# Layer 1's bias add placed behind the first masks of two attention steps, two layer norms handed to ScalarE, and layer 1's attention weights split in six pieces

## The diff under test

Four things are changed. In layer 1, GpSimd adds the output bias to the residual stream (one instruction per half, 128 x 1024) behind the first mask of steps 1 and 2, no longer behind the last mask of steps 0 and 1. The norm of layer 1's attention for the first half (`l == 2`, units 20 and 21) and that of layer 1's feed-forward for the second half (`l == 3`, fourth unit) are computed by ScalarE as `rstd * x + shift`, with `shift = -mean * rstd` made by VectorE in one small instruction; before, VectorE computed them as `(x - mean) * rstd`. Layer 1's attention weights (QKV and output projection) are split in six pieces behind units 7 to 12 (four of 2 x 192 columns, two of 2 x 128), where they were split in two behind units 13 and 14. The waits follow these moves.

```diff
         def weight_piece(n):
-            if n < 2:
-                cols = (slice(0, GW), slice(GW, 3 * DM))[n]
-                return [w[:, :, cols] for w in WQKV], stage_qkv[:, :, cols]
-            dst, src = ((WO, stage_wo), (WQKV, stage_qkv), (WO, stage_wo))[n - 2]
-            return [w[:, :, :] for w in dst], src[:, :, :]
+            if n == 2 or n >= 7:
+                cols = slice(0, DM) if n == 2 else slice(P * (n - 7), P * (n - 6))
+                return [w[:, :, cols] for w in WO], stage_wo[:, :, cols]
+            cols = slice(GW, 3 * DM) if n == 1 else slice(GW * max(n - 3, 0), GW * (max(n - 3, 0) + 1))
+            return [w[:, :, cols] for w in WQKV], stage_qkv[:, :, cols]
...
             def norm_to_features(l, half, c):
-                pe.wait_ge(normed if l % 2 == half else normed_pool, l + 1)
+                if l % 2 != half:
+                    pe.wait_ge(normed_pool, l + 1)
+                elif l < 2:
+                    pe.wait_ge(normed, l + 1)
+                else:
+                    pe.wait_ge(normed_act, l - 1)
                 to_features(half, c, norm_bank(l, half, c))
...
+            def shift(l, half):
+
+                tiles = slice(TPB * half, TPB * (half + 1))
+                dve.wait_ge(rstd_ready, 2 * l + half + 1)
+                dve.scalar_tensor_tensor(SHIFT[:, tiles], MV[:, tiles, 0], -1.0, RSTD[:, tiles], ALU.mult,
+                                         ALU.mult).then_inc(shift_ready, 1)
+
             def normalise(l, half):
...
-            def second_batch_chain(layer, k, norm_at, last):
+            def second_batch_chain(layer, k, last):
...
-                if k == norm_at - 1:
+                if k == 3:
                     root(2 * layer + 1, 1)
-                if k == norm_at:
-                    normalise(2 * layer + 1, 1)
+                    if layer:
+                        shift(3, 1)
+                if k == 4 and layer == 0:
+                    normalise(1, 1)
...
                 if n == 19:
                     variances(0)
                     root(2, 0)
-                if n == 20:
-                    normalise(2, 0)
+                    shift(2, 0)
...
                 hidden(n)
-                second_batch_chain(1, n - FFN_FROM, 3, 4)
+                second_batch_chain(1, n - FFN_FROM, 4)
...
+            def normalise(l, t):
+
+                act.wait_ge(shift_ready, l - 1)
+                ins = act.activation(XN[:, t, :], X[:, t, :], ACT.Identity, bias=SHIFT[:, t:t + 1],
+                                     scale=RSTD[:, t:t + 1])
+                if t % TPB == TPB - 1:
+                    ins.then_inc(normed_act, 1)
...
                 if n == 19:
                     root(2, 0)
+                if n in (20, 21):
+                    for j in range(2):
+                        normalise(2, 2 * (n - 20) + j)
...
-                if n == 13:
-                    split_weights(3)
-                if n == 14:
-                    split_weights(4)
+                if 7 <= n < 13:
+                    split_weights(n - 4)
...
                 if n == FFN_FROM + 2:
                     root(3, 1)
+                if n == FFN_FROM + 3:
+                    for t in tiles_of(1):
+                        normalise(3, t)
                 second_batch_chain(1, n - FFN_FROM, 4)
...
                 if layer and in_layer(c, 0):
                     mask_probs(m, 0)
+                    if c in (1, 2):
+                        add_bias(layer, c - 1)
                     if c == 6:
                         normalise(2 * layer + 1, 0)
                     mask_probs(m, 1)
...
-                if c in (0, 1):
+                if layer == 0 and c in (0, 1):
                     add_bias(layer, c)
...
-                if n == 13:
-                    split_weights(3)
-                if n == 14:
-                    split_weights(4)
+                if 7 <= n < 13:
+                    split_weights(n - 4)
```

More of the change, by code:

```diff
@@ L147, in two_layers @@
         RSTD = sb("rstd", [P, TILES])
+        SHIFT = sb("shift", [P, TILES])
         stage_w = [sb(f"stage_w{s}", [P, WCOLS]) for s in range(2)]
@@ L190, in two_layers @@
         rstd_ready, normed, normed_pool = sem("rstd_ready"), sem("normed"), sem("normed_pool")
+        shift_ready, normed_act = sem("shift_ready"), sem("normed_act")
         xT_ready, xT_hi_done, xT_lo_done = sem("xT_ready"), sem("xT_hi_done"), sem("xT_lo_done")
@@ L358, in project_out @@
                     features_there(context_fill(layer, half, 1) + 1)
-                    pe.wait_ge(wsplit_lo, 2 * layer + 2)
+                    pe.wait_ge(wsplit_lo, 8 if layer else 2)
                 for j in range(2):
@@ L375, in project @@
                     else:
-                        pe.wait_ge(wsplit_lo, 3 if layer else 1)
+                        pe.wait_ge(wsplit_lo, 6 if layer else 1)
                 if unit == 1 and j == 0 and i:
@@ L1046, in _ @@
                     add_down(n - 2)
-                second_batch_chain(0, n, 4, 6)
+                second_batch_chain(0, n, 6)
                 if 10 <= n < 16:
@@ L1181, in split_weights @@
                 (hi, _), src = weight_piece(n)
-                if n != 1:
-                    s, count = ((wqkv_in, 16), None, (wo_in, 16), (wqkv_in, 32), (wo_in, 32))[n]
-                    act.wait_ge(s, count)
+                if n in (0, 3):
+                    act.wait_ge(wqkv_in, 32 if n else 16)
+                if n in (2, 7):
+                    act.wait_ge(wo_in, 16 if n == 2 else 32)
                 if n == 3:
                     act.wait_ge(qkv_ready, 2 * GROUPS)
-                if n == 4:
+                if n == 7:
                     act.wait_ge(proj_out_ready, 4)
@@ L1385, in add_bias @@
                 else:
-                    pool.wait_ge(normed, 2 * layer + 1)
+                    pool.wait_ge(normed_act if layer else normed, 1)
                 own = X[:, TPB * half:TPB * (half + 1), :]
```

## The program it belongs to

```python
x = x + attention_rope(layernorm(x))           # 16 heads of 16, full attention; out @ Wo.T + bo
x = x + moe(layernorm(x))                      # shared expert + 16 experts, top 4 of 16 by group routing
x = x + causal_attention(layernorm(x))         # 16 heads of 16; out @ w_proj + b_proj
x = x + swiglu(layernorm(x))                   # 704 hidden channels, ternary weights with scales

def layernorm(x, eps=1e-5):
    m, v = mean(x, -1), var(x, -1)
    return (x - m) / sqrt(v + eps)
```

## Where the time went without the edit

| | |
|---|---|
| time, median of 3 runs | 561.37 us (559.48 to 563.31) |
| the profiled execution's own time | 560.81 us |
| its span in the profile | 559.1 us |
| TensorE busy | 517.7 us (93% of the span) |
| TensorE weight loads busy (they overlap) | 391.2 us (70%) |
| VectorE busy | 367.4 us (66%) |
| ScalarE busy | 332.1 us (59%) |
| GpSimd busy | 273.3 us (49%) |
| mean granted TensorE clock | 0.973 of full speed |
| chain that ended last, by engine | PE 74%, DVE 13%, ACT 6%, issue 4%, POOL 2% |

### Its profile

How to read it: one execution, slowest core, us unless ns; L and a number is a source line. 1 busy time by engine, 2 the same in 40 slices (tenths; PEclk the granted TensorE clock), 3 DMA queues, 4 the chain that set the end, 5 groups by cost and what they waited for, 6 DMA issues and landing times.

```text
span 559.1 us, 9502 instructions
## 1 busy us (share of the span) xinstructions
PE 517.7 (93%) x3272; PEld 391.2 (70%) x3272; DVE 367.4 (66%) x963; ACT 332.1 (59%) x601; POOL 273.3 (49%) x287
## 2 busy tenths in 40 slices
PE   6889999999989899999899999798899997899995
PEld 6855665567644488888778888576577675568885
DVE  3687777777684567487786455976777776426342
ACT  4147778776677646555354444375677767665441
POOL 8176342432431067579757577343423223346473
PEclk9879999999999999999999999888999999999899
DMA  7200000000100022222232222000000000012122
GB/s 271 103 2 0 2 11 1 1 1 1 58 0 30 0 86 86 85 86 86 84 90 82 86 86 84 30 1 1 1 2 1 1 2 1 2 29 82 60 57 75
DMA packets 10414, 24.69 MB, mean 44 GB/s; under 512 B 1664, under 2 KB 3200, under 8 KB 10368
## 3 DMA queue, kind: packets, MB, share of 16 engines
q1 hardware_dynamic: 10368, 24.10, 13.8%
HBM read 23.04 MB, written 1.05 MB: 43 GB/s over the span
## 4 chain that ended last, share of the span: by engine, by line
PE 74%; DVE 13%; ACT 6%; issue 4%; POOL 2%; DMA 0%; DVEq 0%; ACTq 0%
PE psum L332 13%; PE psum L334 12%; PE psum L333 12%; PE psum L459 10%; PE psum L482 9%; PE psum L469 8%; PE psum L394 5%; DVE maxes L785 2%; ACT probsT L1129 2%; PE psum L338 2%; DVE masked_scores L791 2%; PE psum L630 1%; DVE normed L720 1%; PE psum L446 1%; DVE resid L998 1%
## 5 line engine op out<-in xcount | busy, mean ns | idle before, releaser
L1129 ACT ACTIVATE probsT<-psum 128x512 f32<-128x512 f32 (+3 forms) x256 | 128.7, 520 | 69.6 <-PE psum L469 67.9
L1307 POOL TENSOR_TENSOR we_lo<-stage_w,we_hi 128x768 fp32r<-128x768 f32 x46 | 85.6, 1862 | 86.2 <-ACT we_hi L1194 85.7
L459 PE MATMUL psum<-kT,qT 128*128 128x512 f32 (+3 forms) x256 | 108.6, 429 | 11.8 <-DVE maxes L791 5.2
L785 DVE TENSOR_REDUCE maxes<-psum 128x1 f32<-128x512 f32 x128 | 85.9, 685 | 31.8 <-PE psum L459 30.6
L469 PE MATMUL psum<-qT,kT 128*128 128x512 f32 (+3 forms) x256 | 96.1, 387 | 5.0 <-ACT probsT L1129 4.4
L459 PEld LDWEIGHTS psum<-kT,qT 128*128 128x128 f32 x256 | 50.2, 197 | 48.8 <-DVE maxes L785 23.6
L791 DVE CUSTOM_DVE_ANT_0 masked_scores<-psum,causal_mask 128x128 f32<-128x128 f32 (+3 forms) x128 | 60.8, 486 | 27.8 <-PE psum L459 27.0
L332 PE MATMUL psum<-xT_hi,we_hi 128*128 128x512 f32 x184 | 74.6, 405 | 0.0
L333 PE MATMUL psum<-xT_lo,we_hi 128*128 128x512 f32 x184 | 73.2, 398 | 0.0
L334 PE MATMUL psum<-xT_hi,we_lo 128*128 128x512 f32 x184 | 72.9, 396 | 0.0
L469 PEld LDWEIGHTS psum<-qT,kT 128*128 128x128 f32 x256 | 49.0, 193 | 27.6 <-ACT probsT L1129 14.1
(11 more groups left out here) (142 smaller groups left out, 1048.9 us busy)
## 6 DMA issues: line engine op xcount, KB each, us to landing
stage_w<-in_stream_w SPq DMA_DIRECT2D x46, 384.0 KB, 3.1
stage_qkv<-in_wqkv SPq DMA_DIRECT2D x2, 768.0 KB, 6.5
resid<-in_x SPq DMA_DIRECT2D x2, 512.0 KB, 5.4
out<-resid SPq DMA_DIRECT2D x8, 128.0 KB, 2.0
b_qkv<-in_bqkv SPq DMA_DIRECT2D x2, 384.0 KB, 5.4
stage_wo<-in_wo SPq DMA_DIRECT2D x2, 256.0 KB, 6.7
b_o<-in_bo SPq DMA_DIRECT2D x2, 128.0 KB, 5.6
rope_tables<-in_rope SPq DMA_DIRECT2D x1, 256.0 KB, 8.3
```

Of the source, the lines that this page charges most:

```text
L459: mm = pe.matmul(PS[:, BANK_S1[u % 2], 0:keys], QT[g % 2][:, h // 2, qt * P:(qt + 1) * P], KT[g % 2][:, h, 0:keys], start=True, stop=True)
L785: dve.tensor_reduce(MX[g % 2][:, h, qt:qt + 1], PS[:, BANK_S1[u % 2], 0:keys], AX.X, ALU.max).then_inc(s1_reduced, 1)
L1129: act.activation(PT[:, u % NRING, q0:SEQ], PS[:, BANK_S2[u % 2], q0:SEQ], ACT.Exp, scale=SCALE).then_inc(exp_done, 1)
L1307: pool.tensor_tensor(WE[n % WRING][1][:, :], stage_w[n % 2][:, :], WE[n % WRING][0][:, :].bitcast(F32), ALU.subtract).then_inc(we_lo, 1)
```

## Measured

The edit saved 1.1% of the run time.

| | before | after |
|---|---|---|
| time, median | 560.57 us (559.48 to 563.31, 4 runs) | 554.59 us (553.94 to 554.88, 4 runs) |
| ratio | | 0.9885 (95% interval 0.9845 to 0.9924) |
| span in the profile | 559.1 us | 553.2 us |
| TensorE / VectorE / ScalarE / GpSimd busy | 517.7 / 367.4 / 332.1 / 273.3 us | 516.0 / 359.3 / 335.7 / 273.5 us |

A forecast was written before the change was run, and what follows sets the result against it. TensorE was taken to bound the kernel, busy for 93% of the span; late norm 3.2, bias 3.5, early norm 1.4 and weights 0.4 summed to 8.5 us off, giving 552.9 us, range 549.5 to 557.5.

The forecast's parts named there:

- the weights: Units 7 to 12: pieces of about 0.9 us fit the 1.1 us GpSimd idles per unit; 0.4 us off.
- the bias add: Layer 1's attention: GpSimd's 2.36 us add holds VectorE's splits of the maxima; moving it takes 3.5 us off, clock included.
- the early norm: Layer 1's attention, first half: TensorE waits 1.7 us for a residual sum behind VectorE's 4.07 us norm; 1.4 us off.
- the late norm: Layer 1's feed-forward, second half: ScalarE has four tiles ready before TensorE asks; 3.2 us off, slower clock included.
- its way to a slower kernel: Six pieces, router from unit 10: GpSimd limits its units, half the gains vanish; about 569 us; slower: 0.04.
- the wait near the old place of the weights: Near the old 3.53 us piece: the wait belongs mostly to the router's chain on VectorE, so only 0.4 us off.

## Looking back

### Why the prediction was right in sum and wrong at the weights

The main cause of the 6.0 us is that three pieces of work were taken out of VectorE's way at moments when TensorE waited behind VectorE, less what a fourth piece lost by being put in its way. In the starts of single instructions, layer 1's attention steps with the bias add gave 5.2 us (1.0 us of it lost again later in that layer), the early norm (layer 1's attention, first half) 1.9 us, the late norm (layer 1's feed-forward, second half) 2.9 us, and the split of layer 1's attention weights in six pieces minus 2.7 us, which makes 6.3 us; the start of the kernel was 0.3 us later.

**The step that failed: the weights.** The prediction said that the pieces of about 0.9 us fit the 1.1 us that GpSimd idles in each unit, and took 0.4 us off. The split in six pieces made the kernel slower: alone it took 564.75 us against 559.59 us (ratio 1.0056, 1.0013 to 1.01), and units 9 to 19 became 2.7 us longer in the whole change. The largest piece took 1.01 us and did fit in time. But the gap was not free: in it VectorE ran the router's small instructions of 0.17 to 0.23 us. With the gap filled, three of them that had taken 0.19, 0.18 and 0.22 us took 0.92, 1.88 and 1.82 us, each until one GpSimd instruction ended; VectorE's product for the next unit came late (2.8 us in unit 11), and with it GpSimd's next lo part, and the same happened in the next two units: TensorE waited three times for VectorE's residual sums, 4.0 us in all. With only GpSimd's three pieces moved out of units 10 to 12 the kernel took 548.94 us, with no wait of TensorE left from 235 to 285 us. The prediction named these units and the router as its way to a slower kernel, but by GpSimd becoming the limit (4.0 of 4.2 us). That was not the cause: three pieces as large in units 7 to 9, where VectorE runs no router, cost nothing.

The Trainium skill, "SBUF — State Buffer", section "Who interferes with whom", says that VectorE and GpSimd share a pair of ports that works as an exclusive lock, that a VectorE instruction with two inputs in SBUF contends with a GpSimd instruction that reads SBUF, and that the order of issue decides who blocks. The trace agrees: the router's comparison started at 251.38 us behind a subtraction that started at 251.27 us, and the two ended at 253.20 and 253.12 us. The same section of the Trainium skill lets an instruction with at most one SBUF input, outside the two-port modes, pass. The trace agrees there as well: with the three pieces moved, VectorE's product of a PSUM tile and an SBUF tile started at 244.94 us inside a subtraction (244.78 to 246.63 us) and took 0.69 us, as it does with GpSimd idle. Instructions with one tensor input in SBUF were held too: a split of 128x8 for 2.24 us, a 128x4 instruction of the router for 1.47 us and a norm of four tiles for 5.37 us, all in the kernel before; whether they ran in a two-port mode, no trace here shows.

**A second miss in the same step: the wait near the old place of the weights.** It was put down "mostly" to the router's own chain. But GpSimd held that chain, because the two old pieces left it no gap: the router's last instructions took 1.08, 1.47, 1.05 and 1.74 us there, and 0.47, 0.91, 0.23 and 0.20 us with no piece near, the first two still beside GpSimd's regular subtractions. Moving the weights well was worth 2.05 us against the kernel before, not 0.4 us.

**The bias add: the mechanism was right, the size a little low.** The prediction said that GpSimd's 2.36 us add holds VectorE's split of the maxima, and took 3.5 us off for waits and clock. The bias add moved alone took 556.78 us against 559.59 us, and both splits fell from over 2 us to 0.16 and 0.18 us. Attention steps 0 to 2 of layer 1 gained 5.2 us, about 3.7 us for the wait and 1.4 us for the clock: in an execution with the add in its old place and the clock at 1.00, the same steps were 1.4 us shorter than at 0.94. Late in that attention 1.0 us came back, where the clock was 0.77, against 0.88 before. Why it was lower there was not found; in the kernel with three weight pieces moved, with the add in the same place, only 0.15 us came back, at 0.89.

**The late norm: 2.9 us for 3.2 us, with one step missed.** Handing this norm to ScalarE was to have it ready before TensorE asks for it. Most of VectorE's 5.37 us was GpSimd's doing, as VectorE takes 1.44 us for four tiles where GpSimd makes only memsets. TensorE's wait fell from 2.23 us, but only to 0.90 us, and the clock behind it was 1.00 from 512 to 520 us, where it was 0.79 before (515 to 523 us). What the prediction left out is the new instruction that makes the shift (128x4): GpSimd held it for 1.76 us, where it takes 0.16 us beside an idle GpSimd, and ScalarE waited 1.26 us for it. Without that wait, four tiles of 2.08 us behind ScalarE's cast (done at 510.27 us) would have been ready at an estimated 512.35 us, before TensorE asked (513.75 - 0.90 = 512.85 us). The four tiles themselves took 2.08 us, for the 1.5 to 2 us estimated.

**The early norm: the mechanism right, 1.9 us for 1.4 us.** TensorE's wait of 1.7 us is gone, and units 20 to 24 became 1.9 us shorter in the whole change, in the kernel with the two norms alone, and in the one with only the weights put back.

The terms add up. With the bias add and the norms but the weights as before the kernel took 552.71 us against 560.81 us (ratio 0.984), which is 1.9 us under the whole change in the medians, for 2.7 us by the starts. The total of the kernel with the norms alone did not show them (ratio 0.9969, 0.9934 to 1.0005; seven of its ten executions ran at a mean granted clock below 0.978), though its stages did. That the total lay inside the range owes something to luck: the weights missed by 3.1 us, the late norm by 0.3 us, and the kernel started 0.3 us later, while the bias add, net of what came back, and the early norm gave 1.2 us more than was forecast, and 1.4 us of the bias add's gain hung on the clock of one execution of the kernel before.

### What to carry to other kernels

An idle gap of GpSimd is not free time until VectorE's queue has been read beside it: if VectorE runs small instructions with only SBUF operands in that gap, an instruction of GpSimd placed there can hold each of them until it ends, as it did here (0.92 to 1.88 us for 0.2 us of work). Look in the timeline for VectorE instructions of one form whose durations scatter (0.18 and 1.88 us), and compare their ends with GpSimd's; move GpSimd's work beside VectorE work that reads PSUM, as the bias add was, or give the VectorE work to ScalarE. A gain that hangs on the clock behind a wait should be counted apart from the wait, since one execution has it and another has not.

### What the runs showed of the hardware that was not expected

While GpSimd ran instructions back to back, VectorE got one small instruction through for each of them: a chain of three (128x16 to 128x64) took 0.56, 0.66 and 1.82 us, where instructions of these shapes take 0.17 to 0.23 us with GpSimd idle. VectorE's norm of four tiles took 1.44 us at the start of the kernel before, where GpSimd made only memsets, and 5.37 and 4.07 us beside GpSimd's subtractions. ScalarE's took 2.08 us for four tiles and 1.09 us for two, each at least partly beside them.
